# A fused graph layer and expert layer: the first two row tiles reordered, with masks and a quarter of the scaling on GpSimd

### Which function is being tuned?

```python
# x (4096, 256) f32; adj (4096, 4096) f32, mostly zeros, with a full diagonal
cur  = layernorm(x)                                # over the 256 columns
mask = (adj > 0).astype(f32)
head = mask / max(sqrt(sum(mask * mask, -1)), 1e-12)
inc  = adj + head
x = x + (inc @ cur) / sum(inc, -1)
# then 8 experts of 256 -> 1024 -> 256, the best 2 for each row:
n = layernorm(x)
p = softmax(n @ router_w.T); weights, experts = top_k(p, 2); weights /= sum(weights) + 1e-9
x = x + sum over both of weight * (relu(n @ w1[e].T + b1[e]) @ w2[e].T + b2[e])
```

### What was edited?

GpSimd compares adj with zero and so makes the first four half masks in one step each, and scales x's first group; ScalarE scales the second and fourth group, VectorE the third. The roots of x's first half are taken ahead of any adj work on ScalarE. The first unit of adj is loaded behind three groups of x. TensorE runs first all first halves of tiles 0 and 1, then the second halves, and warms with four matmuls. The splitting of weight chunks begins two tiles later.

```diff
--- before.py
+++ after.py
@@ -324,9 +324,13 @@
             j = 2 * m + b
             return j if isinstance(j, int) and j < 4 else b
 
+        def highs_until(t, h):
+
+            return 2 * h + t + 1 if isinstance(t, int) and t < 2 else 2 * t + h + 1
+
         def chunks_of(t):
 
-            return [t] if t < 4 else [4, 5] if t == 4 else [t + 1] if t < NT - 1 else []
+            return ([], [], [0], [1], [2], [3, 4], [5, 6], [7, 8])[t] if t < 8 else [t + 1] if t < NT - 1 else []
 
         block = ctx.enter_context(nc.Block())
 
@@ -358,8 +362,9 @@
             for g in range(LNG):
                 sp.dma_start(xall[:, g * LNT:(g + 1) * LNT, :],
                              x_v[:, g * LNT:(g + 1) * LNT, :]).then_inc(x_all_in[g], 16)
-                if g > 0:
-                    load_unit(g - 1)
+                if g > 1:
+                    load_unit(g - 2)
+            load_unit(2)
             load_unit(3)
             sp.dma_start(rw[:, :, :], rw_t).then_inc(small_in, 16)
             sp.dma_start(b1[:, :], b1_t).then_inc(small_in, 16)
@@ -405,6 +410,8 @@
 
             for t in range(NT):
                 for h in range(2):
+                    if t < 2:
+                        sp.wait_ge(mask_ready, 2 * t + h + 1)
                     if t < NT - 2:
                         sp.wait_ge(low_ready, 2 * t + h + 1)
                         load_unit(2 * t + h + 4)
@@ -484,6 +491,21 @@
                             table, bass.IndirectOffsetOnAxis(slots[:, c, u:u + 1], 0),
                             entry[:, c, u, :], None).then_inc(table_put, 16)
 
+            def first_mask(t, h):
+                n = 2 * t + h
+                pool.wait_ge(adj_in[n], 16)
+                pool.tensor_scalar(mu[t][h], adj_sb[:, n, :], 0.0, None, ALU.is_gt).then_inc(mask_ready, 1)
+
+            first_mask(0, 0)
+            pool.wait_ge(stats_ready, 1)
+            for t in range(LNT):
+                ins = pool.tensor_scalar(xall[:, t, :], xall[:, t, :], rstd[:, t:t + 1], shift[:, t:t + 1],
+                                         ALU.mult, ALU.add)
+            ins.then_inc(ln_ready[0], 1)
+            first_mask(0, 1)
+            first_mask(1, 0)
+            first_mask(1, 1)
+
             pool.wait_ge(wlow_ready, HE * NCH)
             for e in range(HE):
                 pool.memset(mark[:, e:e + 1], 0.0).then_inc(w_in[e], W_LOADED * (e + 1))
@@ -577,7 +599,9 @@
                 act.activation(mu[t % 4][h].bitcast(BF16), adj_sb[:, n % 4, :], ACT.Relu).then_inc(positive_ready, 1)
 
             def make_mask(t, h):
-                act.wait_ge(positive_ready, 2 * t + h + 1)
+                act.wait_ge(positive_ready, 2 * (t - 2) + h + 1)
+                if t == 2:
+                    act.wait_ge(mask_ready, 4 + h)
                 act.activation(mu[t % 4][h], mu[t % 4][h].bitcast(BF16), ACT.Sign).then_inc(mask_ready, 1)
 
             def make_high(t, h):
@@ -643,22 +667,32 @@
                 act.activation(ez[:, :, :], z[:, :, :], ACT.Exp).then_inc(exp_ready, 1)
 
             act.preload_act_table_set("natural_log_exp_and_others")
-            positive(0, 0)
-            make_mask(0, 0)
+            x_root(0)
             make_high(0, 0)
-            x_root(0)
-            norm(0)
+            norm(1)
             cur_high(0)
             cur_high(1)
-            positive(0, 1)
-            make_mask(0, 1)
+            x_root(1)
+            make_high(1, 0)
             make_high(0, 1)
-            x_root(1)
-            norm(2)
+            norm(3)
             cur_high(2)
             cur_high(3)
-            for t in range(NT):
-                if t > 0:
+            make_high(1, 1)
+            positive(2, 0)
+            make_mask(2, 0)
+            count_root(0)
+            positive(2, 1)
+            copy_spread(0)
+            scale_mask_sums(0)
+            count_root(1)
+            make_mask(2, 1)
+            copy_spread(1)
+            make_high(2, 0)
+            scale_mask_sums(1)
+            make_high(2, 1)
+            for t in range(2, NT):
+                if t > 2:
                     make_high(t, 0)
                     make_high(t, 1)
                 if t % 2 and t >= 3:
@@ -769,18 +803,21 @@
                 return dve.scalar_tensor_tensor(y, a, 1.5, y0, ALU.add, ALU.mult)
 
 
-            def group_stats(g):
+            def group_stats(g, part=slice(0, LNT)):
                 dve.wait_ge(x_all_in[g], 16)
-                for t in range(g * LNT, (g + 1) * LNT):
+                for t in range(g * LNT, (g + 1) * LNT)[part]:
                     count_step(dve.bn_stats(stats[:, t, :], xall[:, t, :]))
 
-            def group_scales(half):
+            def group_vars(half):
                 tiles = slice(2 * half * LNT, 2 * (half + 1) * LNT)
                 after()
                 for t in range(tiles.start, tiles.stop):
                     count_step(dve.bn_aggr(mv[:, t, :], stats[:, t, :]))
                 after()
                 dve.tensor_scalar(var[:, tiles], mv[:, tiles, 1], EPS, None, ALU.add).then_inc(x_var_ready, 1)
+
+            def group_scales(half):
+                tiles = slice(2 * half * LNT, 2 * (half + 1) * LNT)
                 dve.wait_ge(x_root_ready, half + 1)
                 then(newton_step(rstd[:, tiles], var[:, tiles], newton[:, tiles], root[:, tiles]))
                 then(dve.tensor_scalar(rstd[:, tiles], rstd[:, tiles], CUR_UP, None, ALU.mult))
@@ -789,9 +826,9 @@
 
             def make_low(t, h):
                 n = 2 * t + h
-                dve.wait_ge(high_ready, n + 1)
+                dve.wait_ge(high_ready, highs_until(t, h))
                 wait(dve, low_done, t - 1)
-                if t < 2:
+                if n == 3:
                     dve.wait_ge(table_put, 16)
                 dve.scalar_tensor_tensor(low[t % 2][h], adj_sb[:, n % 4, :], ADJ_UP, high[t % 2][h], ALU.mult,
                                          ALU.subtract).then_inc(low_ready, 1)
@@ -1042,22 +1079,37 @@
 
             group_stats(0)
             group_stats(1)
+            group_vars(0)
+            group_stats(2, slice(0, 2))
             group_scales(0)
-            norm(1)
+            group_stats(2, slice(2, LNT))
+            group_stats(3)
+            group_vars(1)
             make_low(0, 0)
-            group_stats(2)
-            group_stats(3)
             group_scales(1)
-            norm(3)
+            norm(2)
             make_low(0, 1)
-            for g in range(LNG):
-                cur_low(g)
-            for t in range(NT):
-                if t > 0:
-                    make_low(t, 0)
+            cur_low(0)
+            cur_low(1)
+            make_low(1, 0)
+            cur_low(2)
+            cur_low(3)
+            counts(0)
+            make_low(1, 1)
+            counts(1)
+            head_scale(0)
+            for t in range(2):
+                for h in range(2):
+                    add_mask(t, h)
+                for h in range(2):
+                    add_high(t, h)
+                if t == 0:
+                    head_scale(1)
+            residual(0)
+            for t in range(2, NT):
+                make_low(t, 0)
                 counts(t)
-                if t > 0:
-                    make_low(t, 1)
+                make_low(t, 1)
                 if t == NT - 1:
                     for j in range(4):
                         tokens(j // 2, j % 2)
@@ -1070,8 +1122,7 @@
                 if t % 4 == 0 and t >= 8:
                     list_places((t - 8) // 4)
                 head_scale(t)
-                if t > 0:
-                    residual(t - 1)
+                residual(t - 1)
                 if t % 2 == 0 and t >= 2:
                     variances((t - 2) // 2)
                 for h in range(2):
@@ -1131,7 +1182,7 @@
 
             pe.wait_ge(consts, CONSTS)
             pe.wait_ge(ch_ready, 1)
-            warm(12)
+            warm(4)
 
             def mask_pass(q, r, h):
                 t, o = 4 * q + r, macc[r % 2][:, 0:D + 1]
@@ -1147,7 +1198,7 @@
 
             def high_pass(q, r, h):
                 t, o = 4 * q + r, acc[r % 2][:, 0:D + 1]
-                wait(pe, high_ready, 2 * t + h + 1)
+                wait(pe, high_ready, highs_until(t, h))
                 if h == 0:
                     wait(pe, num_ready, t - 1)
                 for jj in range(UJ):
@@ -1216,20 +1267,10 @@
             def period(q, r):
 
                 first = isinstance(q, int) and q == 0
-                if first and r == 0:
-                    for h in range(2):
-                        pe.wait_ge(ch_ready, 2 * h + 2)
-                        mask_pass(0, 0, h)
-                        high_pass(0, 0, h)
-                        low_pass(0, 0, h)
-                    spread_scales(0, 0)
-                    return
                 mask_pass(q, r, 0)
                 mask_pass(q, r, 1)
                 if r == 0 and not (isinstance(q, int) and q < 2):
                     ranks(q - 2)
-                if first and r == 1:
```

(20 more changed lines are left out.)

### Where does the old version spend its time?

One profiled execution on the slowest core, in us unless ns is written; L12 is line 12 of the kernel. 1 busy time (PEld: TensorE's weight loads), 2 busy tenths in 40 slices (PEclk: granted clock), 3 DMA queues, 4 the chain that ended last, 5 costly groups with the idle time before them and its releaser, 6 DMA issues.

```text
span 969.6 us, 24953 instructions
## 1 busy us (share of the span) xinstructions
PE 910.2 (94%) x8452; PEld 810.9 (84%) x8453; DVE 734.2 (76%) x1526; ACT 625.4 (64%) x834; POOL 314.8 (32%) x239
## 2 busy tenths in 40 slices
PE   0689999999999999999996998999999999999995
PEld 0478888888888888888885897999898999899994
DVE  5889999999999999999987755555556655555553
ACT  4799999999999999999962333443334433444331
POOL 1000001305022050310505554555445554555433
PEclk9899999999999999999998999999999999999998
DMA  9636568687877877688719943233222332233222
GB/s 340 238 113 231 202 195 269 156 296 194 276 254 186 292 211 268 220 220 284 215 65 341 256 69 57 45 49 52 51 43 44 49 53 48 43 49 49 54 33 33
DMA packets 63452, 148.93 MB, mean 154 GB/s; under 512 B 13872, under 2 KB 40752, under 8 KB 53552
## 3 DMA queue, kind: packets, MB, share of 16 engines
q1 hardware_dynamic: 46304, 127.54, 41.4%
q0 software_dynamic: 17104, 20.85, 13.1%
HBM read 116.25 MB, written 32.11 MB: 153 GB/s over the span
## 4 chain that ended last, share of the span: by engine, by line
PE 81%; DVE 7%; DMA 4%; ACT 3%; issue 3%; POOL 2%; SPq 1%; POOLq 0%; DVEq 0%; ACTq 0%
PE PS L1162 10%; PE PS L1155 10%; PE PS L1173 10%; PE PS L1143 10%; PE PS L1314 6%; PE PS L1280 6%; PE PS L1316 6%; PE PS L1282 6%; PE PS L1281 6%; PE PS L1315 6%; PE PS L1296 2%; DMA W<-w_split 1%; DMA W<-adj_u 1%; PE PS L1201 1%; DVE W L796 1%
## 5 line engine op out<-in xcount | busy, mean ns | idle before, releaser
L694 ACT ACTIVATE R<-PS,b 128x256 f32<-128x256 f32 x312 | 130.8, 470 | 254.6 <-PE PS L1282 254.1
L520 POOL DMA_INDIRECT out<-stage,dest x78 | 139.9, 1794 | 173.3 <-DVE stage L1033 137.2
L483 POOL DMA_INDIRECT table<-entry,slots x64 | 90.8, 1419 | 270.5 <-DVE slots L920 253.4
L1280 PE MATMUL PS<-R,W 128*128 128x256 f16 x624 | 170.1, 273 | 3.4 <-issue 2.2
L1314 PE MATMUL PS<-W,R 128*128 x624 | 170.1, 273 | 0.7 <-DVE R L1004 0.4
L1281 PE MATMUL PS<-R,W 128*128 128x256 f16 x624 | 170.1, 273 | 0.0
L1315 PE MATMUL PS<-W,R 128*128 x624 | 170.1, 273 | 0.0
L1282 PE MATMUL PS<-R,W 128*128 128x256 f16 x624 | 170.1, 273 | 0.0
L1316 PE MATMUL PS<-W,R 128*128 x624 | 170.1, 273 | 0.0
L796 DVE SCALAR_TENSOR_TENSOR W<-W 128x2048 f16<-128x2048 f32 x64 | 145.7, 2283 | 4.5 <-ACT W L588 4.2
L577 ACT ACTIVATE W<-W 128x2048 bf16<-128x2048 f32 x64 | 121.7, 1902 | 11.3 <-DMA W<-adj_u 11.2
(11 more groups left out here) (158 smaller groups left out, 1322.3 us busy)
## 6 DMA issues: line engine op xcount, KB each, us to landing
W<-adj_u SPq DMA_DIRECT2D x64, 1024.0 KB, 8.0
stage<-w_all SPq DMA_DIRECT2D x32, 512.0 KB, 5.0
W<-w_split SPq DMA_DIRECT2D x12, 1024.0 KB, 13.0
w_split<-stage_h SPq DMA_DIRECT2D x24, 256.0 KB, 3.2
w_split<-stage_l SPq DMA_DIRECT2D x24, 256.0 KB, 3.4
W<-x SPq DMA_DIRECT2D x4, 1024.0 KB, 10.5
x1t<-x SPq DMA_DIRECT2D x16, 256.0 KB, 2.8
xn_rows<-xnt_hl SPq DMA_DIRECT2D x16, 256.0 KB, 6.9
```

What stands on the lines that cost most here:

```text
L520: pool.indirect_dma_start(out, bass.IndirectOffsetOnAxis(dest[b][:, s:s + 1], 0), y_out[b][:, s, :], None, compute_op=ALU.add).then_inc(y_ ...
L1280: pe.matmul(o, w1h, x_high, start=(c == 0), stop=False)
```

### How long did it take before?

| what | value |
|---|---|
| median of 3 runs | 972.63 us (972.53 to 973.0) |
| the profiled execution, its span | 971.38 us, 969.6 us |
| TensorE (PE) busy | 910.2 us, 94% of the span |
| VectorE (DVE), ScalarE (ACT) busy | 734.2 us, 625.4 us |
| GpSimd (POOL) busy | 314.8 us |
| mean of a Relu, a Sign, a high part (L577, L581, L588) | 1902, 1903, 1903 ns |
| mean of a low part (L796) | 2283 ns |

### Did it help?

About level: a run takes 0.44% more time than it did.

The changed kernel takes 976.76 us (median of 6 runs, 975.16 to 977.73), beside 972.58 us for the kernel before: a ratio of 1.0044, 95% interval 1.0031 to 1.0056. It is slower by about 4 us where 963 us was forecast. Its profiled execution took 976.27 us, with a span of 974.2 us.

The account below looks back on a forecast made before the run. TensorE was taken to bound the kernel, so the end moves with the third tile's mask pass: 10.8 us earlier, less about 1 us for doubled weight chunks, giving 963 us, range 959.5 to 968 us.

Parts of the forecast that it names:

- x's first half: Normalized x for TensorE at the kernel's start: ScalarE was to have this half whole at about 26 us, not 28.2.
- The step that failed: Start of the kernel: masks and scaling on GpSimd at 2.5 and 4 us, x's halves whole at about 26 and 38 us.
- A compare of 2048 columns: Mask making on GpSimd: estimated at 2.5 us, beside a cast of 128 columns that took 0.29 us there.
- The eight scalings: Scaling of x's first group, moved to GpSimd: estimated at 4 us for all eight.
- the third tile's mask pass: First TensorE work left in its old order: to start near 57.5 us instead of 68.23, 10.8 us earlier.
- The slack for TensorE's slow clock: TensorE before x's second half: five halves to run in between, so it hardly waits and its slow clock hides there.
- x's second half: Normalized x for TensorE: ScalarE was to have this half whole at about 38 us, not 42.9.
- The double weight chunks: Weight chunks two to a tile in three tiles, 1.22 us each on VectorE: about 1 us comes back.
- The way to slower that was named: GpSimd takes 10 us a mask instead of 2.5, the fourth mask comes near 65 us, kernel 978 us; slower 6%.
- the first u pass: TensorE after six halves to 49 us, the row scales and VectorE's sums: to start near 53.5 us.

### Why was the prediction wrong?

**The main cause.** GpSimd's compares hold VectorE's steps while both run, and VectorE was then computing the scales and scalings of the second half of x, on the path to TensorE. In the changed kernel one step on 16 columns took 3.58 us instead of 0.17, another 0.60 instead of 0.17, and eight scalings took 9.10 us instead of 2.67: together 10.3 us more. With the three later compares left out, the kernel took 967.14 us, 4.4 us under the kernel before on the same chip; with them it is 4.2 us over. Adding three compares whose results nobody uses to the old kernel made it 8 us slower (979.7 us beside 971.57). So leaving the later compares out turned the loss into a gain (at most 1.7 us of it because GpSimd's scaling was also faster there), and adding compares to the kernel before made a loss by itself.

**The step that failed.** The prediction priced GpSimd's steps by their own length alone, made that length too short, and left VectorE's steps at the lengths that they had while GpSimd was idle. It had x's first half whole for TensorE at 26 us and its second half at 38 us; they came at 31.7 and 49.9 us. Nearly all of the 5.7 us at the first half lies in GpSimd's steps in front of it: its compare and its scalings took 5.39 and 6.41 us where 2.5 and 4 were forecast. Between the halves lay 18.1 us where 12 were forecast. With the three later compares left out it was 11.5 us, so the hold on VectorE cost 6.6 us there; the rest of its 10.3 us fell into time in which ScalarE still had its own part to scale.

GpSimd was idle from 5 to 75 us of the old trace, so no row there had this price. The Trainium skill names the contention, in "SBUF — State Buffer", section "Who interferes with whom": VectorE and GpSimd share one pair of ports, and a VectorE step with two SBUF inputs contends with a GpSimd step that reads SBUF. For a VectorE step in a two-port mode, which tensor_scalar can enter, it says that whichever engine issues first has the pair for its whole instruction and the other is blocked. The traces agree with that for tensor_scalar, which was released when the compare ended (37.80 us against a compare from 32.41 that took 5.35), though none shows which mode the step ran in. For two-input steps the section gives no length of the hold; here they ended 3.65 to 3.70 us after a compare of 5.35 to 5.39 us began.

**GpSimd's own cost was also too low.** A compare of 2048 columns was forecast at 2.5 us beside a cast of 128 columns that took 0.29 us; it took 5.35 to 5.39 us. No working for the 2.5 us is given, and sixteen times the cast would have been 4.6 us. The eight scalings were forecast at 4 us and took 6.41. One of them took 2.66 us beside a VectorE low part with two inputs, where the shortest took 0.54 us, so the hold goes both ways. In the run without the later compares no low part ran beside the scalings, and the eight took 4.30 us: their own price was nearly right.

The slow scaling did harm twice. ScalarE waited 6.08 us for it before it could round x's first half, and it pushed the compares into VectorE's way. With the scaling moved back to ScalarE the kernel took 970.67 us. There x's first half came no earlier (28.01 us beside 28.03), because x arrived later in that execution and the first compare held VectorE's shift. But the compares were over 5.2 us sooner, VectorE's steps for the second half were held for 5.4 us and not 10.3, and the third tile's mask pass, the first work left in its old order, came 4.7 us sooner. With the later compares left out as well, the first half was rounded from 25.87 us.

**The slack for TensorE's slow clock was not there.** It was forecast that TensorE would hardly wait for x's second half, and that its slow stretch would hide in the time to spare. TensorE waited 7.47 us for x's second half, and behind that 16 matmuls took 3.62 us, where 1.92 is usual; the granted clock was 0.50 of full speed (the level of 1.2 GHz) from 50 to 53 us and 0.71 on average from 50 to 60 us. With the three compares left out, the wait was 0.98 us and the same 16 matmuls took 1.93 us.

**What was right.** TensorE bounds the rest, and what the head gains or loses arrives at the end: with the later compares left out the third tile's mask pass moved by 9.4 us, and so did the span. The new order is no loss: with all masks computed but the first group's scaling on ScalarE the kernel took 970.67 us, 0.9 us under the one before, and with the later compares left out as well 965.27 us, 6.3 us under it. The second figure has three half masks that no engine makes, so it does not show what a kernel that makes them would gain. The double weight chunks were priced at about 1 us; they cost 1.4 us. With them moved to tiles 2 to 4 the kernel took 975.49 us beside 976.76, a difference within the spread of the runs, but the 1.4 us that tiles 7 to 10 had taken longer were gone. The 4.2 us of loss are about 2.8 us from the head and 1.4 us from the chunks. The way to slower that was named, a compare of 10 us and TensorE waiting for the fourth mask, is not what happened: TensorE waited for no mask.

**What stays open.** With the later compares left out and the scaling back on ScalarE, the third tile's mask pass came at 60.95 us, where 57.5 was forecast for the change itself. Of these 3.4 us, 2.4 were there when the first u pass began (55.90 us, 53.5 forecast), behind x's second half that came at 41.1 us and not 38. Its first half was whole at 29.6 us and not 26, as ScalarE had two groups to scale there. The u pass took the other 1.0 us (5.05 us up to the next pass, 4 forecast; granted clock 0.68). How the changed kernel would do with its compares placed where VectorE has no such steps was not tried.

### What carries over to other kernels?

Work moved to an idle GpSimd is free only where VectorE has nothing on the path at that moment: look up which VectorE steps will run beside it, and price them as held for most of each GpSimd step (here 3.65 us or all of a compare of 5.35). A VectorE step on a few columns that suddenly takes microseconds, with no idle time before it, is the sign of this in a profile; the page of busy shares calls it work. Work out the cost of a GpSimd step in the open: an estimate of 2.5 us, where a step of a sixteenth of the columns took 0.29, was off by a factor of two, and plain proportion (4.6 us) would have come nearer.

### What did the runs show of the hardware that was not expected?

- A GpSimd compare of 2048 fp32 columns took 5.35 to 5.39 us whether VectorE waited beside it or not. One, in the run with the scaling on ScalarE, was due while a VectorE low part with two inputs ran (26.00 to 28.28 us) and took 6.28 us from 27.23.
- VectorE steps with two tensors as input ended 3.65 to 3.70 us after the compare began, in six cases in four runs, and one that began 4.15 us into a compare took its usual 0.18 us. TENSOR_SCALAR steps went on only when the compare ended. When one compare followed the next at once, few VectorE steps got through between them: of the eight scalings the first two took until 44.17 us, and six followed within 2 us.
- VectorE's statistics were not held: eight on 256 columns took 2.71 us beside the first compare's end and the scaling, as they did with GpSimd idle.
